# The loop's end moved to another place in the step on VectorE and ScalarE, in a two-sequence attention and routed-FFN kernel

**Profiler page.** The page is one execution under the profiler, slowest core; times in us unless marked ns, Lnnn a source line. Parts: engine busy times, 40 slices in busy tenths (PEclk is TensorE's granted clock), DMA queues, the critical chain, the costliest instruction groups (busy, mean ns, idle before and its releaser), DMA issues.

```text
span 2811.7 us, 40540 instructions
## 1 busy us (share of the span) xinstructions
PE 2625.1 (93%) x12356; PEld 2076.9 (74%) x12356; DVE 2222.9 (79%) x4125; ACT 1825.3 (65%) x3735; POOL 668.2 (24%) x496
## 2 busy tenths in 40 slices
PE   5799999999999999999999999999999999999974
PEld 4577787777787777787777877777777777877753
DVE  6579888688887878868688887879878788688864
ACT  5466776576776667657576766666766676666554
POOL 2111222221222221222212222212222221222221
PEclk9899999899999999989899999999999999999986
DMA  7334443343443433434344434334434343434310
GB/s 267 134 121 150 150 152 133 116 139 135 150 152 118 149 117 138 150 107 156 112 138 147 153 129 137 135 130 141 163 123 147 122 143 125 149 123 147 120 60 30
DMA packets 93653, 380.20 MB, mean 135 GB/s; under 512 B 7058, under 2 KB 7698, under 8 KB 60948
## 3 DMA queue, kind: packets, MB, share of 16 engines
q1 hardware_dynamic: 93460, 378.41, 39.3%
HBM read 336.44 MB, written 41.94 MB: 135 GB/s over the span
## 4 chain that ended last, share of the span: by engine, by line
PE 53%; DVE 30%; issue 10%; ACT 5%; POOL 1%; DVEq 0%; DMA 0%; ACTq 0%; SPq 0%; POOLq 0%
PE proj_ps L935 12%; PE proj_ps L936 11%; PE proj_ps L937 11%; DVE raw_mix L1201 4%; PE turn_ps L895 4%; PE head_ps L958 3%; DVE mix_lo L1208 3%; DVE va L1234 2%; PE head_ps L1094 2%; PE head_ps L1096 2%; PE head_ps L1095 2%; DVE dx L1186 2%; DVE tg L1248 2%; DVE x L1276 2%; ACT mix_hi L586 2%
## 5 line engine op out<-in xcount | busy, mean ns | idle before, releaser
L935 PE MATMUL proj_ps<-mix_hi,w_slot 128*128 128x512 f32 x2048 | 869.3, 424 | 23.4 <-POOL mix_lo L480 10.3
L936 PE MATMUL proj_ps<-mix_lo,w_slot 128*128 128x512 f32 x2048 | 818.5, 400 | 0.0
L937 PE MATMUL proj_ps<-mix_hi,w_slot 128*128 128x512 f32 x2048 | 818.2, 400 | 0.0
L487 POOL TENSOR_TENSOR head_rs<-head_ve,mhalf 128x64 f32<-128x64 f32 x32 | 337.6, 10549 | 1045.4 <-DVE head_ve L1252 1045.4
L935 PEld LDWEIGHTS proj_ps<-mix_hi,w_slot 128*128 128x128 f32 x2048 | 392.0, 191 | 114.3 <-DVE va L1234 20.7
L937 PEld LDWEIGHTS proj_ps<-mix_hi,w_slot 128*128 128x128 f32 x2048 | 390.2, 191 | 95.2
L936 PEld LDWEIGHTS proj_ps<-mix_lo,w_slot 128*128 128x128 f32 x2048 | 392.2, 192 | 81.7 <-issue 7.9
L1201 DVE SCALAR_TENSOR_TENSOR raw_mix<-dx,vec,xnT 128x512 f32<-128x512 f32 x512 | 354.8, 751 | 5.9 <-POOL mix_lo L480 2.3
L586 ACT ACTIVATE mix_hi<-raw_mix 128x1024 fp32r<-128x1024 f32 x256 | 266.1, 1052 | 91.3 <-DVE raw_mix L1201 86.4
L1208 DVE TENSOR_TENSOR mix_lo<-raw_mix,mix_hi 128x1024 fp32r<-128x1024 f32 x252 | 297.2, 1221 | 26.3 <-ACT mix_hi L586 25.3
L958 PE MATMUL head_ps<-va,cst 128*128 128x512 f32 x256 | 147.0, 704 | 95.9 <-DVE tg L1241 84.5
(11 more groups left out here) (184 smaller groups left out, 5079.1 us busy)
## 6 DMA issues: line engine op xcount, KB each, us to landing
w_slot<-w_stream SPq DMA_DIRECT2D x250, 1024.0 KB, 5.0
xa<-x SPq DMA_DIRECT2D x32, 1024.0 KB, 5.3
x<-x SPq DMA_DIRECT2D x32, 1024.0 KB, 5.3
out<-x SPq DMA_DIRECT2D x32, 1024.0 KB, 8.4
w_stream<-w_slot SPq DMA_DIRECT2D x2, 2048.0 KB, 9.5
w_plain<-w_proj SPq DMA_DIRECT2D x3, 1024.0 KB, 7.3
w_stream<-o_hi SPq DMA_DIRECT2D x2, 1024.0 KB, 4.5
w_stream<-o_lo SPq DMA_DIRECT2D x2, 1024.0 KB, 5.0
```

Of the source, the lines that this page charges most:

```text
L487: pool.tensor_tensor(head_rs[:].rearrange("p g h -> p (g h)"), head_ve[:], mhalf[:], ALU.pow).then_inc(head_rs_done, 1)
L935: pe.matmul(proj_ps[m][:], weight[:, m, 0, cols], hi, start=(c == 0), stop=False)
L936: pe.matmul(proj_ps[m][:], weight[:, m, 0, cols], lo, start=False, stop=False)
L937: last = pe.matmul(proj_ps[m][:], weight[:, m, 1, cols], hi, start=False, stop=(c == C - 1))
```

**Starting point.**

- Time before, median of 3 runs: 2817.08 us (2797.34 to 2822.93)
- Profiled execution: 2813.55 us, span 2811.7 us
- Mean granted TensorE clock: 0.956
- TensorE matmuls busy: 2625.1 us (93%), 12356
- VectorE busy: 2222.9 us (79%)
- ScalarE busy: 1825.3 us (65%)
- GpSimd busy: 668.2 us (24%)
- DMA: mean 135 GB/s
- Chain that ended last: PE 53%, DVE 30%, issue 10%, ACT 5%, POOL 1%

**Computes.**

```python
def layer(x):
    x = x + ln(attn(ln(x)))
    x = x + ln(ffn(ln(x)))
    return x

def attn(x):                       # token shift, linear recurrence, norm over 16 heads of 32
    x_shift = roll(x, 1, axis=1)
    mix = lambda m, W, b: (m * x + (1 - m) * x_shift) @ W.T + b
    g, r, k, v = mix(mg, Wg, bg), mix(mr, Wr, br), mix(mk, Wk, bk), mix(mv, Wv, bv)
    kv = k * v
    acc_t = exp(-exp(w)) * acc_(t-1) + kv_t
    rw = r * (acc + u * kv)
    o = sigmoid(g) * (rw - mean(rw)) * rsqrt(var(rw) + 1e-5)     # per head
    return o @ Wo.T + bo

def ffn(x):                        # two-stage routing, a spline's size, a direction
    cluster = argmax(calibrate(x @ cluster_sigs.T))              # 8 clusters
    tile = argmax(calibrate(x @ sigs.T) within the cluster)      # 8 tiles of it
    comp = tanh(gelu(x @ w1 + b1) @ w2 + b2)                     # 2 numbers a token
    mag = relu(comp @ spline_w1[tile] + spline_b1[tile]) @ spline_w2[tile] + spline_b2[tile]
    y = x + mag * directions[tile] * output_scale
    return ln(y) * gamma + beta
```

**Patch.** On VectorE and ScalarE the body of a step is cut in two, a head and a tail, with the same instructions in the same order. The first head of the loop is run ahead of it, the loop begins with that step's tail and ends with the head of the next round's first step. So the branch of the loop comes behind the variance of the heads on VectorE (`head_variance`, line 1252) and behind the tanh of the compressed input on ScalarE (`comp`, line 694). The loop stays, with as many rounds, and the programs of TensorE, GpSimd and SyncE keep their schedule.

```diff
+        def schedule_turned(eng, head, tail):
+            flags = [(True, True, False, False), (True, True, True, False)] + 2 * [(True, True, True, True)]
+            for n in range(4):
+                head(Step(n // 2, n % 2, n), *flags[n])
+                tail(Step(n // 2, n % 2, n), *flags[n])
+            full = (True, True, True, True)
+            head(Step(2, 0, 4), *full)
+            with eng.Fori(2, BLOCKS - 1) as j:
+                tail(Step(j, 0, 4), *full)
+                head(Step(j, 1, 5), *full)
+                tail(Step(j, 1, 5), *full)
+                head(Step(j + 1, 0, 6), *full)
+            j = BLOCKS - 1
+            tail(Step(j, 0, 2 * j), *full)
+            ends = [(False, True, True, True), (False, False, True, True), (False, False, False, True)]
+            for k in range(3):
+                n = 2 * j + 1 + k
+                head(Step(n // 2, n % 2, n), *ends[k])
+                tail(Step(n // 2, n % 2, n), *ends[k])
...
         @block.scalar
-            def body(s, do_mix, do_proj, do_norm, do_end):
+            def head(s, do_mix, do_proj, do_norm, do_end):
...
                     act.activation(comp[:], turn_ps[0][:, 0:2 * G].rearrange("p (g o) -> p g o", g=G),
                                    ACT.Tanh).then_inc(comp_done, 1)
+
+            def tail(s, do_mix, do_proj, do_norm, do_end):
+                a, h, e = (s.back(k) for k in (-1, 1, 2))
                 if do_proj:
                     values(s, 1)
...
-            schedule(act, body)
+            schedule_turned(act, head, tail)
...
         @block.vector
-            def body(s, do_mix, do_proj, do_norm, do_end):
+            def head(s, do_mix, do_proj, do_norm, do_end):
...
                 if do_norm:
                     head_variance(h)
+
+            def tail(s, do_mix, do_proj, do_norm, do_end):
+                a, h, e = (s.back(k) for k in (-1, 1, 2))
                 if do_end:
                     magnitude(e)
...
-            schedule(dve, body)
+            schedule_turned(dve, head, tail)
```

**Effect.** Faster: a run takes 3.6% less time than it did.

| | before | after |
|---|---|---|
| Median | 2813.82 us (4 runs, 2797.34 to 2822.93) | 2711.39 us (4 runs, 2708.55 to 2712.69) |
| Ratio to before, 95% interval | | 0.9641 (0.9594 to 0.9688) |
| Profiled execution, span | 2813.55 us, 2811.7 us | 2708.55 us, 2706.7 us |
| Mean granted TensorE clock | 0.956 | 0.984 |
| TensorE matmuls busy | 2625.1 us | 2558.6 us |

The change is faster by 102.4 us in the medians (2813.82 - 2711.39), of 135 us that were forecast. These are the first lines of the page after: the span, the busy time of TensorE (the count of matmuls is that of before), and the granted clock in 40 slices.

The account below looks back on a forecast made before the run. The prediction took VectorE's loop-end stall, with TensorE waiting behind it, to bound the kernel there. Gaining 11.04 us at each of 12 to 12.5 loop ends, 2817 - 135 gave 2682 us, range 2662 to 2712.

Parts of the forecast that it names:

- The main cause: At the loop's end, between cluster choice and tile scores, VectorE stands 3.52 us on issue alone, and TensorE waits for it.
- The stall is paid more than once: From scores to variance of the heads: 11.04 us extra, 3.66 us TensorE idle and 7.38 us slower matmuls, about three times over.
- The gain of 11.04 us at each loop end: Stretch from scores to variance of the heads falls from 31.58 to 20.54 us at each loop end, 132 to 144 us altogether.
- some 10 us: After TensorE's long idle at the loop end, its matmuls run at the lower clock level for about this long.
- the upper end of the stated range: 2712 us, held for a milder miss in which TensorE's clock still falls in some rounds after the change.
- 12 to 13 loop ends: Number of loop ends expected to gain 11.04 us each; the forecast time took 12 to 12.5 of them.
- Both step ends alike: After the change, the stretches at the loop end and the other step end look alike, both at full clock.
- ScalarE's loop end fits behind the tanh: ScalarE's 3.32 us of loop-end issue fits into its 4.07 us idle time before the next value projection.
- The other side: Both stalls outgrow their gaps and stop TensorE twice a round with clock falls, giving 2949 us; slower by over 1% 0.03.

**Why the prediction was right in its mechanism and wrong in its size.**

**The main cause.** The jump back of VectorE's loop stood in the middle of the chain that TensorE waits for there, between the choice of the cluster and the tile scores, and held it for 3.4 to 3.7 us in each of twelve rounds. With VectorE's loop end alone moved behind the variance of the heads, the kernel was as fast (2710.63 us) as with the whole change (2711.39 us, from 2813.82). There VectorE waits 5.07 us for ScalarE's copy of the tables at both step ends of a round, with a jump or without, so the jump is hidden. The twelve stretches with a jump back, each from VectorE's first instruction on the scores (`sc`) to the variance of the heads (`head_ve`), fell from 348.88 to 246.28 us, by 102.60 us; the span fell by 105.0 us. The 2.4 us between the two are a balance: 6.8 us less in the rest of the program, of which 2.2 us lie between the stretches, less the 4.4 us that the step ends in the loop's middle gained in length (below).

**The stall is paid more than once: right, but 2.4 times and not three.** The prediction said that TensorE idles longer and then runs at a lower clock, so that the stall is paid about three times over. The twelve stalls of VectorE sum to 42.4 us, and the stretches lost 102.60 us with them. In the twelve stretches TensorE was busy for 289.55 us before, beside 12 x 19.26 = 231.12 us at full clock: 58.4 us are slower matmuls. It was idle for 348.88 - 289.55 = 59.3 us, beside 12 x 1.27 = 15.2 us: 44.1 us are idle time. With this idle time of the kernel before filled by 18 useless matmuls a round and VectorE's stall unchanged at about 3.5 us, the clock stayed at 1.00, the twelve stretches took 58.0 us less, and the kernel took 2753.62 us, 57 us less than the kernel before beside it (2810.81 us). That is the 58.4 us, found by taking away TensorE's idle time and nothing else.

The Trainium skill describes this in "TensorE: Matmul & The Clock Gate", section "HAM oscillation — how this bites in real kernels": waits between bursts of matmuls (there for DMA) bring the clock down, and the loss is paid again at each of them. The trace agrees: the clock was 0.64 to 0.93 in each of the twelve stretches with a jump back, where TensorE stood for 4.85 to 5.08 us, and 1.00 at the step ends between, where it stood for 1.27 us.

**The gain of 11.04 us at each loop end: this step failed.** The forecast of 135 us less, 2682 us, was this gain times the number of loop ends. It was read from a single round, about 1360 us into the span, and multiplied by 12 to 12.5. That round had one of the five long falls (clock 0.64 to 0.77, stretches of 29.53 to 34.98 us); the other seven took only 25.77 to 26.47 us. The mean of the twelve is 29.07 us, so the excess over 20.54 us is 8.53 us and not 11.04, and 12 x 8.53 = 102.4 us and not 135. The idle part was the same in all (about 3.7 us); the clock part, read as 7.38 us, was 1.7 to 10.6 us with a mean of 4.87. One round could show the mechanism, but not its mean; the windows of all twelve step ends show it at once. The prediction's "some 10 us" at the lower level doesn't fit its own round either: there the slow matmuls lasted from 1370.75 to about 1386.2 us, 15.5 us. The time of 2711.39 us lies just under the upper end of the stated range (2712 us), and that is luck: this end was kept for a clock that still falls in some rounds after the change, and it was 1.00 in all twelve stretches.

**12 to 13 loop ends: 12.** The last round leaves the loop without a jump, and the stretch there took 20.75 us already before, with no issue time in front of the tile scores.

**Both step ends alike: nearly.** The prediction expected the step end where two rounds join and the one in the loop's middle to take the same time. Where two rounds join the stretch takes 20.51 to 20.53 us after, but in the loop's middle 20.83 to 20.89 us, against 20.48 to 20.55 us before. The difference sits between ScalarE's exponential and VectorE's first instruction behind it: 0.92 us where two rounds join and 1.28 us in the loop's middle, in VectorE's timeline after:

```profile
1312.14 0.18 DVE L1320 TENSOR_SCALAR den<-ex 128x32 f32<-128x32 f32 x1 [0.92 <-ACT ex L839]
...
1393.10 0.18 DVE L1320 TENSOR_SCALAR den<-ex 128x32 f32<-128x32 f32 x1 [1.28 <-ACT ex L839]
```

Over thirteen step ends it sums to 4.4 us. It also appears with VectorE's loop end moved alone (20.82 to 20.88 us) and not with ScalarE's moved alone (20.48 to 20.55 us), so it comes with VectorE's; what it is was not found.

**ScalarE's loop end fits behind the tanh: right, but worth nothing.** It fits there (4.06 us of idle time, ended by TensorE), and moved alone it left the time where it was (2813.81 us beside 2810.81, ratio 1.0020 with an interval of 0.9988 to 1.0052). Left in its old place while VectorE's was moved, it held ScalarE for 2.15 and 1.08 us, and the stretch took 20.51 us all the same.

**The other side: did not happen.** As the way to a slower kernel the prediction named that the two jumps outgrow the waits they were moved under and stop TensorE twice a round. Neither outgrew its wait. TensorE, GpSimd and SyncE kept their loop ends between two bodies, and the stretch there is 20.53 us with a clock of 1.00.

**What to carry to other kernels.**

A loop's end cost VectorE 3.4 to 3.7 us a round here, and its place in the body was free: turn the loop (run its first part ahead, and end it with the first part of the next round) so that its end falls where the engine waits longer for another one anyway, and do so first for the engine on the chain of waits. A stall that stops TensorE can cost more in the clock than in idle time (58.4 us beside 44.1 us here), so count both, and read the windows of every round before multiplying, because the clock's part differed sixfold between rounds that look alike. Where a stall can't be moved, matmuls in the gap are worth a trial: 18 useless ones a round kept the clock at 1.00 here and won 57 us.

**What the runs showed of the hardware.**

In the kernel before, the jump back held VectorE for 3.44 to 3.67 us between two instructions at each of the twelve. ScalarE stood for 1.96 to 2.25 us ahead of the squares, and for 0.85 to 1.11 us ahead of the table load behind them; in the round that leaves the loop it was 0.17 us and nothing. In eight rounds the profile puts the first of these waits down to TensorE, but the matmuls that write the squares' input ran no later than elsewhere: they began 2.4 us into the stretch with a jump and without. TensorE's timeline shows no gap at its own loop end. At the round that leaves the loop without a jump VectorE showed no gap at all, so it is the jump that costs, and not the loop's bookkeeping.

The Trainium skill, in "Runtime: NRT & Kernel Launch", section "Instruction fetch mechanics", says that instructions are fetched ahead in sequence only, and that a taken branch out of the fetched window waits for the fetch of its target. The gaps at the twelve jumps and none at the exit agree with it; no run here shows the fetch itself.

The same idle time of TensorE, 4.85 to 5.08 us, was followed by slower matmuls that cost between 1.7 and 10.6 us within the stretch; in the two longest the lower clock ran on past its end, where the way to the next step end took 61.24 us and not 60.1. What sets that length was not found. It changes between executions, too: with ScalarE's loop end alone moved, and the stall left, the twelve stretches held six long falls and not five. That may be why the runs with the stall spread so far (2797 to 2826 us for the kernel before, 2708.55 to 2712.69 after), but no run tests it.
